# Attention: later slots for the turn of o, the projection and the rot turn, and another order on GpSimd

**Profile.** The page is one execution under the profiler, slowest core; times in us unless marked ns, Lnnn a source line. Parts: engine busy times, 40 slices in busy tenths (PEclk is TensorE's granted clock), DMA queues, the critical chain, the costliest instruction groups (busy, mean ns, idle before and its releaser), DMA issues.

```text
span 613.3 us, 13733 instructions
## 1 busy us (share of the span) xinstructions
PE 540.6 (88%) x4259; PEld 400.4 (65%) x4259; DVE 437.1 (71%) x1211; ACT 317.0 (52%) x639; POOL 211.6 (35%) x332
## 2 busy tenths in 40 slices
PE   2589988889889898889986999999999999999994
PEld 1367655555555555555553568888888888888893
DVE  6668776776676766766686645787968796877765
ACT  1214566665665656666564464544555454546441
POOL 7741533322332133321312102343425261616131
PEclk9969998999898988999898699999999999999998
DMA  8531222112221122212300010010101010100000
GB/s 241 192 112 37 72 81 80 47 46 72 79 78 42 44 72 79 62 37 60 103 13 11 2 55 1 1 41 3 45 1 43 0 43 0 43 0 26 1 18 18
DMA packets 33654, 30.66 MB, mean 50 GB/s; under 512 B 3223, under 2 KB 32452, under 8 KB 33492
## 3 DMA queue, kind: packets, MB, share of 16 engines
q1 hardware_dynamic: 33620, 30.23, 17.0%
HBM read 10.78 MB, written 2.14 MB: 21 GB/s over the span
## 4 chain that ended last, share of the span: by engine, by line
PE 58%; DVE 22%; issue 7%; ACT 7%; POOL 2%; DMA 1%; SPq 1%; ACTq 1%; DVEq 0%; POOLq 0%
PE smax L845 15%; PE pv L755 11%; PE st L1009 5%; PE smax L1034 4%; PE pv L794 3%; DVE v_blocks L1349 3%; DVE gen_t L1371 2%; PE mx L894 2%; DVE st L1183 2%; PE pv L805 2%; DVE gen_abs L1371 2%; PE st L851 2%; PE mx L777 2%; PE pv L788 2%; ACT qk L640 2%
## 5 line engine op out<-in xcount | busy, mean ns | idle before, releaser
L1274 DVE TENSOR_REDUCE row_max<-smax 128x2 f32<-128x512 f32 x256 | 173.1, 687 | 84.4 <-PE smax L845 79.9
L625 ACT ACTIVATE prob<-st 128x512 f32<-128x512 f32 x256 | 148.8, 598 | 122.8 <-PE st L851 121.5
L698 ACT ACTIVATE prob<-smax,vec_cols 128x512 f32<-128x512 f32 x128 | 86.3, 684 | 101.3 <-PE smax L1034 101.3
L845 PE MATMUL smax<-stacks 60*128 60x256 f32 x512 | 125.8, 340 | 8.6 <-DVE row_max L1274 7.8
L851 PE MATMUL st<-stacks 62*128 62x256 f32 x512 | 125.0, 338 | 0.3 <-ACT prob L625 0.2
L845 PEld LDWEIGHTS smax<-stacks 60*128 60x128 f32 x512 | 79.3, 200 | 62.3 <-DVE row_max L1274 29.5
L1034 PE MATMUL smax<-stacks 128*128 128x512 f32 x384 | 119.7, 420 | 0.0
L1009 PEld LDWEIGHTS st<-ew_rot,prob 128*128 128x128 f32 x768 | 99.3, 191 | 20.7 <-ACT prob L698 8.9
L1009 PE MATMUL st<-ew_rot,prob 128*128 128x128 f32 x768 | 102.4, 276 | 7.7 <-ACT prob L698 7.7
L851 PEld LDWEIGHTS st<-stacks 62*128 62x128 f32 x512 | 78.3, 198 | 2.4 <-ACT prob L625 1.3
L755 PE MATMUL pv<-prob,v_blocks 128*32 128x256 f32 x1024 | 77.7, 426 | 0.0
(11 more groups left out here) (213 smaller groups left out, 755.4 us busy)
## 6 DMA issues: line engine op xcount, KB each, us to landing
stacks<-qk_parts SPq DMA_DIRECT2D x128, 128.0 KB, 2.4
w_ffn<-in_w_ffn SPq DMA_DIRECT2D x1, 2051.0 KB, 16.4
gate_b<-mod_dram SPq DMA_DIRECT2D x16, 128.0 KB, 2.9
mod_b<-mod_dram SPq DMA_DIRECT2D x16, 128.0 KB, 2.9
out<-prob SPq DMA_DIRECT2D x8, 256.0 KB, 2.3
stacks<-max_rows SPq DMA_DIRECT2D x64, 8.0 KB
mod_b<-mod_dram SPq DMA_DIRECT2D x16, 64.0 KB, 3.1
w_attn<-in_w_attn SPq DMA_DIRECT2D x1, 768.0 KB, 6.2
```

Of the source, the lines that this page charges most:

```text
L625: act.activation(prob[:, n % 8, :], st_bank[n % 2][:], ACT.Exp, scale=SCALE).then_inc(exp_done, 1)
L698: act.activation(hid[:, c % 4, :], smax_bank[c % 2][:], ACT.Gelu, bias=b1c[:, c:c + 1]).then_inc(gelu_ok, 1)
L845: return pe.matmul(smax_bank[n % 2][:, SEQ * t:SEQ * (t + 1)], q_stack[row:row + TERMS, un, m, P * t:P * (t + 1)], k_stack[row:row + TERMS ...
L1274: dve.tensor_reduce(row_max[:, (u + 1) % 2, place(n, u + 1)[2], :], smax_bank[n % 2][:].rearrange("p (t k) -> p t k", t=TPB), AX_X, ALU.ma ...
```

**Timings so far.**

- median of 3 runs: 615.41 us (607.9 to 621.2)
- the profiled execution: 615.06 us
- span of the profile: 613.3 us
- TensorE matmul busy: 540.6 us (88%)
- VectorE busy: 437.1 us (71%)
- ScalarE busy: 317.0 us (52%)
- GpSimd busy: 211.6 us (35%)
- mean granted TensorE clock: 0.951

**Computes.**

```python
# x: (16, 256, 128); 16 heads of 8 dims; every key is in reach
h = layernorm(x) * (1 + ca) + sa
q, k, v = (h @ w + b for w, b in ((wq, bq), (wk, bk), (wv, bv)))
p = softmax(q @ k.T / sqrt(8))          # for each head and batch
x = x + ga * ((p @ v) @ wo + bo)
h = layernorm(x) * (1 + cb) + sb
xn = layernorm(h) * ln_g + ln_b
abel = gelu(xn @ aw1 + ab1) @ aw2 + ab2
nonabel = moe(xn, gate_w, gate_b, ew1, eb1, ew2, eb2, top=2)
for i in range(4):
    nonabel = nonabel @ expm(gens[i])
gate = sigmoid(concat([abel, nonabel]) @ gc_w + gc_b)
x = x + gb * (h + abel * (1 - gate) + nonabel * gate)
```

**Patch.** Eight entries of the table get other slots: the turn of o's second half goes from 4 to 6, o_back from 8 to 9, the projection from 9 to 11, the rot turn from 12 to 13 and the turn of o's first half from 13 to 14, with the evacuations, the normalisation and the residual that belong to them. On GpSimd the split of q and k moves behind the norm of x and behind the split of the maxima of the next batch's first half.

```diff
 SLOT = dict(
-    x_turn=0, qk=2, max_turn1=2, pv3=1, o_turn1=4, v=5, pv0=6, o_back=8, project=9, pv1=10, max_turn0=11,
-    square_turn=12, o_turn0=13, pv2=15, square=15,
-
-    x_modulate=0, o_evac1=1, max_evac1=2, qk_bias=3, v_evac=6, o_back_evac=8, o_evac0=11, max_evac0=11,
-    square_turn_evac=13,
-
-    square_take=1, stats=3, normalise1=5, residual=10, square_due=14, normalise0=15,
+    x_turn=0, qk=2, max_turn1=2, pv3=1, v=5, o_turn1=6, pv0=6, o_back=9, pv1=10, project=11, max_turn0=11,
+    square_turn=13, o_turn0=14, pv2=15, square=15,
+
+    x_modulate=0, o_evac1=1, max_evac1=2, qk_bias=3, v_evac=6, o_back_evac=9, o_evac0=11, max_evac0=12,
+    square_turn_evac=14,
+
+    square_take=1, stats=3, normalise1=7, residual=12, square_due=14, normalise0=15,
 )
...
                 if f == -4:
                     pool.memset(x_keep[:, TILES:TILES + TPB, :], 0.0).then_inc(x_pad, 1)
-                if 0 <= f + 3 < BATCH:
-                    b3 = b + 3
-                    need(pool, qk_ok, b3 + 1)
-
-                    if f > -3:
-                        pool.wait_ge(stack_in[(u + 2) % BUFS], stacked(b + 2, (u + 2) % BUFS))
-                        settle(pool, p_settled)
-                        split_qk(pool, b3)
                 if 0 <= f + 4 < BATCH + (f == 1):
...
                 if 0 <= f + 1 < BATCH:
                     split_max(b + 1, (u + 1) % BUFS, 0)
+                if 0 <= f + 3 < BATCH:
+                    b3 = b + 3
+                    need(pool, qk_ok, b3 + 1)
+
+                    if f > -3:
+                        pool.wait_ge(stack_in[(u + 2) % BUFS], stacked(b + 2, (u + 2) % BUFS))
+                        settle(pool, p_settled)
+                        split_qk(pool, b3)
```

**Effect.** Change in run time: +3.2%.

| | before | after |
|---|---|---|
| median of 10 runs | 612.6 us (607.9 to 621.2) | 635.45 us (629.42 to 646.25) |
| the profiled execution | 615.06 us | 643.1 us |
| span of the profile | 613.3 us | 641.3 us |
| TensorE matmul busy | 540.6 us | 551.1 us |
| mean granted TensorE clock | 0.951 | 0.925 |

The kernel became slower: ratio 1.0324, with a 95% interval of 1.0275 to 1.0373. Forecast were 606 us in a range of 596 to 617.

A forecast was written before the change was run, and what follows sets the result against it. TensorE was taken to bound the attention stage, with 21.4 us of waits as the bound of the gain. About 0.8 us a step kept made some 10 us: 615.4 - 10 is about 605; likeliest 606 us, range 596 to 617.

The forecast's parts named there:

- That TensorE bounds the stage, so that only its idle time can be gained: Attention stage: a 19.70 us step holds 18.00 us of TensorE matmul, so time falls only by the idle share, some 1.7 us.
- the bound of 1.7 us a step: Attention step: TensorE's idle share of 19.70 us, claimed as the most by which the time can fall.
- That three waits of TensorE go, 21.4 us in all: TensorE's waits for the q and k bias (14.8 us), o's copy (4.9 us) and at the projection (1.7 us) vanish.
- That 0.4 to 0.7 us a step is given back, so that some 10 us stay: Score pairs of slots 3 to 5 and slots 7 to 9 meet new waits, leaving some 10 us over the steps.
- the 0.8 us a step that the forecast kept: Attention step: net gain after new waits at the score pairs, about 0.8 us of 1.5.
- the 1.5 us reckoned with: Attention step: the gain before give-back, of which about 0.8 us was to be kept.
- That the maxima land at about 246.3 us, with a margin of just under 1 us: Step's end: row maxima, issued at 243.2, land behind q and k's transfers (ending near 245); next step needs them about 247.
- That the strongest way to a slower time is this margin failing, 1.5 us late a step and 625 us: Slot 0: late maxima stall TensorE for more than the change saves, about 625 us; slower by over 2% had chance 0.09.

**Why the prediction was wrong.**

**The main cause.** The split of q and k was moved to a later place in GpSimd's step, and SyncE issues the eight stack copies that follow from it ahead of the copies of the row maxima, which the first scores of the next step need. These eight take SyncE 5.10 us. In the step read, the maxima were ready at 235.97 us, went out at 238.81 and were in the stack at about 241.3, while TensorE was free at 239.46: it stood idle for 1.83 us at the start of the step, and for 24.0 us in 13 such waits over the stage. The whole change took 635.45 us against 612.6 us. With the new order on GpSimd alone the kernel took 638.22 us against 613.58 us. With the whole change, but SyncE issuing the maxima ahead of the stack copies, it took 594.45 us; with the new slots and the old order, 594.97 us. So the order turned a gain of 2.8% into a loss of 3.2%, and two swapped blocks on SyncE give the gain back.

**That TensorE bounds the stage, so that only its idle time can be gained.** Right that it bounds, but the bound of 1.7 us a step was too low. The step that it was read from took 19.70 us and held 18.00 us of matmul, part of it at half clock; with the new slots alone a step holds 16.39 us of matmul and takes 17.90 us.

**That three waits of TensorE go, 21.4 us in all.** These were the waits for the bias of q and k, for the copy of o ahead of the rot turn, and ahead of the projection. Right: none of the three is left with the change.

**That 0.4 to 0.7 us a step is given back, so that some 10 us stay.** Right in kind, but mis-sized twice. With the new slots alone 23.7 us are spent waiting for the reductions, against 7.8 us before, so 15.9 us, or some 1.3 us a step, are given back, about twice what was reckoned. Left out was the clock. From one issue of the maxima to the next, twelve steps before took 19.44 us on the mean: 18.5 to 18.7 us in the four where the clock held and 19.6 to 20.1 us in the eight where it fell. With the new slots alone they took 18.00 us, and the clock held in all. So some 0.6 us a step (7 us) is the waits' own net gain, and some 0.8 us a step (10 us) is half clock that no longer comes. The new slots alone gained 18.6 us (613.58 to 594.97), not 10; that 0.6 us lies near the 0.8 us a step that the forecast kept is partly luck, as more wait went (21.4 us over twelve steps are 1.8 us a step, against the 1.5 us reckoned with) and more came back.

**That the maxima land at about 246.3 us, with a margin of just under 1 us.** This is the step that failed: the maxima were forecast 0.7 us ahead of their need and came 1.83 us behind it. The forecast did put them behind the stack copies on SyncE. But it read the 5.10 us of the stack copies and the 1.25 us of the maxima as transfers that end in landing. They are the time in which SyncE issues. A copy lands 2.4 us after its issue (median of the stack copies), and in the step read the maxima's issue ended at 239.96, 1.34 us before they were in the stack. The other 1.2 us is the place of the stack copies: their issue was to end 2 us ahead of the need (245 of 247) and ended 0.8 us ahead of it (238.67 of 239.46). In the trace of before the maxima were ready 4.5 us ahead of the end of the squaring, behind which the next step's first scores come (243.17 to 247.63); with the change, which also has ScalarE write them one slot later, they are ready 3.5 us ahead (235.97 to 239.46), and 2.84 us of queue and 2.5 us of issue and landing don't fit. The Trainium skill's page "Perfetto Trace Analysis" (section "DMA Instruction — HWDGE (DVE, Sync)") states that the time shown for such an instruction ends when the sequencer is free again, and leaves the data's movement out. The trace agrees: the maxima's row ends at 239.96, and the scores that wait for them start at 241.30.

**That the strongest way to a slower time is this margin failing, 1.5 us late a step and 625 us.** The mechanism was named rightly, with a chance of 0.09, and it was priced too low. The stall is mostly 1.7 to 2.1 us; seven of twelve steps of the change take 19.7 to 20.0 us (18.00 and the stall make 19.8), and in the other five the clock falls, and they take 21.3 to 22.0 us.

What is not settled: why the clock falls behind a wait in some steps and not in others.

**What to carry to other kernels.**

SyncE issued its copies here one after another in program order, at some 0.6 us each. So when a producer is moved back, look at what is issued behind its copies and how soon that is needed; put the copy with the near deadline first. The duration of a copy's row is the issuer's time, and what counts for a deadline is when the data is ready, plus what the issuer still has ahead of it, plus the time from issue to landing. Moving an issue to a busy engine can just move the price: with ScalarE issuing the maxima, each pair took it 1.07 us, and the kernel took 611.76 us, some 17 us more than the 594.45 us with SyncE issuing them first (measured on two chips, on which the kernel before took 612.86 and 613.58 us).

**What the runs showed of the hardware that was not expected.**

**Issuing eight copies takes longer than landing one.** Eight copies of 128 KB took SyncE 5.10 us to issue, 0.6 us each, where one lands 2.4 us after its issue; two of 8 KB took 1.1 us, nearly as much for one. The Trainium skill's page "DMA: Bandwidth & Descriptors" (section "Issuing engines are not separate DMA queues") states that issuing from several engines saves only the sequencer's time to start a copy, which is usually small beside the copy. Here it was not small: 2.84 us of it stood ahead of the maxima.

**Half clock came behind short waits, but not behind each.** In the trace of before (windows of one step; the number before the last two is the granted clock, 1.00 for 2.4 GHz), TensorE works 0.71 us of the 2 us in which it waits 1.3 us for the bias of q and k, and the granted clock, full till then, is partly 0.5 (1.2 GHz) in the 4 us that follow:

```profile
228.00:232.00 4.00, 4.00 (x41) 2.46 (x43) 2.71 (x4) 2.67 (x6) 0.00 (x0) 1.00 0.00 0
232.00:234.00 2.00, 0.71 (x10) 0.34 (x6) 1.74 (x6) 1.82 (x4) 0.28 (x1) 1.00 0.08 25
234.00:238.00 4.00, 4.00 (x35) 2.46 (x36) 1.91 (x5) 1.49 (x3) 3.56 (x6) 0.71 0.28 75
```

With the change the same is seen behind the wait for the maxima:

```profile
240.00:242.00 2.00, 0.70 (x6) 0.57 (x6) 0.06 (x1) 0.06 (x1) 0.00 (x0) 0.95 0.03 9
242.00:246.00 4.00, 4.00 (x29) 2.02 (x28) 2.39 (x4) 2.48 (x5) 0.00 (x0) 0.60 0.00 0
```

The place of the turn of o's second half, with its wait for the bias, was tried both ways. With the new slots alone, where TensorE has no wait of over 0.7 us within a step, the clock was 1.00 from 60 to 300 us; with that turn put back in its old slot, and its 1.3 us wait with it, the clock was 0.94 there and the kernel took 609.36 us. But such a wait alone is not enough. With the old slots and the new order on GpSimd, the same wait comes in each of the five steps from 184 to 285 us, and a stall of some 1.6 us at the start of the step besides, and the clock was full in them:

```profile
184.00:285.00 101.00, 83.23 (x814) 51.92 (x810) 66.83 (x141) 60.10 (x130) 29.78 (x60) 1.00 0.22 60
```

With ScalarE issuing the maxima, TensorE has 12 waits of up to 1.1 us from 60 to 300 us, and the clock was 0.99. What else it takes for the clock to fall is open.
